# The causal mask of the first attention's scores: a VectorE add on the slot in place of four TensorE matmuls

## The diff under test

The four mask matmuls of a diagonal score step are gone. VectorE adds a table `mask_columns` (128 x 128, fp32, -1e30 below the diagonal), broadcast over the two heads, to the 128 x 2 x 128 block of the slot in place; it waits for the fill, and ScalarE's exponential of that step waits for it through a new semaphore. In VectorE's order the add stands where the score step stands in the list of steps. The mask of the row maxima stays on TensorE.

```diff
 INCREMENTS = {
+    "score_masked": lambda s: 1 if s[0] == "score" and s[4] >= 4 * s[3] else 0,
...
                         for h in range(2):
                             last = nc.tensor.matmul(sl[:, h, a:], one_row[rows_of[h]], less[rows_of[h], q],
-                                                    start=False, stop=not diagonal)
-                        if diagonal:
-                            last = add_mask(sl[:, :, a:a + P], const["mask_k"])
+                                                    start=False, stop=True)
...
                         act.wait_ge(filled, after("filled", step))
+                        if kt >= 4 * c:
+                            act.wait_ge(score_masked, after("score_masked", step))
...
+                    if INCREMENTS["score_masked"](step):
+                        c, kt = step[3:]
+                        dve.wait_ge(filled, after("filled", step))
+                        a = first(c, kt)
+                        block = slot_of(step)[:, :, a:a + P]
+                        nc.vector.tensor_tensor(block, block, const["mask_columns"][:, None, :].broadcast_to([P, 2, P]),
+                                                ALU.add).then_inc(score_masked, 1)
...
-        "mask_k": halves(np.tril(np.full((P, P), masked), -1)),
+        "mask_columns": np.tril(np.full((P, P), masked), -1).astype(f),
```

More of the change, by code:

```diff
@@ L355, in attention_a @@
         max_done = s.sem("max_done")
+        score_masked = s.sem("score_masked")
         row_loaded = s.sem("max_rows_loaded")
@@ L473, in _ @@
                         q = slice(c * CW + a, (c + 1) * CW)
-                        diagonal = kt >= 4 * c
                         for n_part, (k_part, q_part) in enumerate(((hi, hi), (lo, hi), (hi, lo))):
@@ L1922, in finish @@
         return self.tiles
-CONST_NAMES = ("centre", "mean", "ones", "ident", "eps", "causal", "ident_halves", "neg_ident_bf", "mask_q", "mask_k", "zeros_bf")
+CONST_NAMES = ("centre", "mean", "ones", "ident", "eps", "causal", "ident_halves", "neg_ident_bf", "mask_q", "mask_columns", "zeros_bf")
 def build(nc, dram, out):
@@ L2103, in shape_constants @@
         "ident_halves": halves(np.eye(P)), "neg_ident_bf": (-np.eye(P)).astype(b),
-        "mask_q": halves(np.triu(np.full((P, P), masked), 1)), "mask_k": halves(np.tril(np.full((P, P), masked), -1)),
+        "mask_q": halves(np.triu(np.full((P, P), masked), 1)), "mask_columns": np.tril(np.full((P, P), masked), -1).astype(f),
         "zeros_bf": np.zeros((P, 2 * P), b),
```

## The computation

```python
att = jnp.einsum('bhqd,bhkd->bhqk', q, k) * jnp.asarray(scale, x.dtype)
mask = jnp.tril(jnp.ones((t, t), dtype=bool))
att = jnp.where(mask[None, None], att, jnp.asarray(-jnp.inf, x.dtype))
att = jax.nn.softmax(att, axis=-1)
y = jnp.einsum('bhqk,bhkd->bhqd', att, v)
y = y.transpose(0, 2, 1, 3).reshape(b, t, H * VD)
return y @ W_out.T + b_out
```

## Where the time went without the edit

| | before |
|---|---|
| median of 3 runs | 2628.45 us |
| the profiled execution, its own time | 2632.17 us |
| its span in the trace | 2630.2 us |
| mean granted TensorE clock, share of full speed | 0.959 |
| busy in the span: PE, DVE, ACT, POOL | 89%, 71%, 62%, 41% |
| slot instructions of the first attention, first and last start | 30.6 us, 1020.8 us after the span's start |

### Profiler output for the unedited kernel

One profiled execution on the slowest core, in us unless ns is written; L12 is line 12 of the kernel. 1 busy time (PEld: TensorE's weight loads), 2 busy tenths in 40 slices (PEclk: granted clock), 3 DMA queues, 4 the chain that ended last, 5 costly groups with the idle time before them and its releaser, 6 DMA issues. The chain is left out here.

```text
span 2630.2 us, 35092 instructions
## 1 busy us (share of the span) xinstructions
PE 2336.9 (89%) x13635; PEld 880.7 (33%) x13635; DVE 1863.9 (71%) x1618; ACT 1620.0 (62%) x1974; POOL 1078.0 (41%) x436
## 2 busy tenths in 40 slices
PE   4999999999999998885999999999999999997787
PEld 2444444444444443431222222222222222222353
DVE  4554546464555551543899999999999999996565
ACT  2333333333343334544999999999999999994533
POOL 1576767676776765000232323323323323322201
PEclk7899999999999998997999999999999999998889
DMA  2010101000010102003111120110110110110000
GB/s 87 13 33 6 37 10 30 17 22 17 23 25 14 33 2 80 6 0 76 24 17 14 15 29 13 16 17 13 28 17 13 16 17 13 17 14 17 0 2 17
DMA packets 214598, 56.65 MB, mean 22 GB/s; under 512 B 197025, under 2 KB 209057, under 8 KB 213793
## 3 DMA queue, kind: packets, MB, share of 16 engines
q1 hardware_dynamic: 213568, 54.21, 10.4%
q10 hardware_dynamic: 864, 0.20, 0.0%
HBM read 29.05 MB, written 4.19 MB: 13 GB/s over the span
## 5 line engine op out<-in xcount | busy, mean ns | idle before, releaser
L895 POOL TENSOR_TENSOR hs_exps<-hs_exps,hs_r_total 128x2560 f32<-128x2560 f32 x64 | 361.4, 5648 | 841.2 <-ACT hs_r_total L1047 841.2
L550 ACT ACTIVATE aa_probs<-aa_slot 128x1024 f32<-128x1024 f32 (+1 forms) x320 | 286.5, 895 | 521.0 <-PE aa_slot L481 300.0
L578 POOL TENSOR_TENSOR aa_den<-aa_den,aa_probs 128x1024 f32<-128x1024 f32 (+3 forms) x264 | 533.2, 2020 | 98.6 <-ACT aa_probs L550 76.7
L1029 ACT ACTIVATE hs_rounded<-hs_slot 128x1024 bf16<-128x1024 f32 x512 | 487.7, 1067 | 17.9 <-PE hs_slot L952 17.8
L1037 ACT ACTIVATE hs_exps<-hs_slot 128x1024 f32<-128x1024 f32 x512 | 476.6, 1050 | 21.0 <-PE hs_slot L952 20.2
L1103 DVE TENSOR_TENSOR hs_exps<-hs_exps,hs_total 128x2048 f32<-128x2048 f32 (+1 forms) x192 | 393.6, 2105 | 26.9 <-ACT hs_total L1044 26.9
L642 DVE TENSOR_REDUCE aa_part_max<-aa_slot 128x2 f32<-128x1024 f32 (+3 forms) x288 | 304.4, 1087 | 117.0 <-PE aa_slot L458 74.0
L952 PE MATMUL hs_slot<-l1a_q_stack,l1a_k_tile 48*128 48x512 bf16 x2048 | 354.9, 388 | 23.8 <-DMA l1a_k_tile<-part_scratch 17.3
L944 PE MATMUL hs_slot<-hs_maxima,net_w_neg_ident_bf 128*128 128x512 bf16 x1024 | 288.3, 384 | 72.8 <-DVE hs_maxima L1083 72.8
L494 PE MATMUL aa_acc_y<-aa_probs,aa_values 128*64 128x512 f32 (+3 forms) x1280 | 309.7, 563 | 0.0
L1091 DVE TENSOR_TENSOR hs_part_sums<-hs_exps 128x2048 f32<-128x2048 f32 x128 | 289.8, 2300 | 9.3 <-ACT hs_exps L1037 9.3
(11 more groups left out here) (216 smaller groups left out, 2476.3 us busy)
## 6 DMA issues: line engine op xcount, KB each, us to landing
aa_across_swapped<-aa_across SPq DMA_DIRECT2D x128, 128.0 KB, 2.3
l1a_k_tile<-part_scratch SPq DMA_DIRECT2D x756, 16.0 KB
l0b_w_ff_tw<-in_ff_tw SPq DMA_DIRECT2D x2, 2048.0 KB, 10.8
l1a_v_padded<-l1a_v_by_token SPq DMA_DIRECT2D x256, 16.0 KB, 2.0
part_scratch<-ph_parts SPq DMA_DIRECT2D x8, 384.0 KB, 3.6
l1a_q_stack<-part_scratch SPq DMA_DIRECT2D x48, 64.0 KB
trig_w_trig<-in_trig SPq DMA_DIRECT2D x1, 2048.0 KB, 7.4
aa_weights<-in_aa_pairs SPq DMA_DIRECT2D x8, 192.0 KB, 2.2
```

Of the source, the lines that this page charges most:

```text
L550: nc.scalar.activation(probs_of(step[2:])[:, :, a:], sl[:, :, a:], ACT.Exp, scale=1.0 / 8.0).then_inc(act_read, 1)
L578: nc.gpsimd.tensor_tensor(dst, dst, src, ALU.add).then_inc(added, 1)
L895: nc.gpsimd.tensor_tensor(e, e, rtot[:, None, :].broadcast_to([P, POOL_HEADS, CW]), ALU.mult).then_inc(pool_scaled, 1)
L1029: nc.scalar.activation(rounded[:, g % 2, places(j)], slot[:, no % SLOTS], ACT.Copy).then_inc(read, 1)
```

## A guess before measuring

The prediction took TensorE to bound the first attention. Losses of 1.3 + 1.1 + 1.7 us less a saving of 3.5 gave +0.6 us a pair, +5 us in all: 2633 us, between 2612 and 2652.

## On the chip

Slower: a run takes 0.89% more time than it did.

The kernel after the change takes 2654.66 us (median of 4 runs, 2652.57 to 2655.77) against 2628.14 us (median of 4, 2623.82 to 2632.01). The ratio is 1.0089, 95% interval 1.0076 to 1.0103: slower by 0.9%. The profiled executions differ by 22.9 us (2655.05 against 2632.17).

The account below looks back on a forecast made before the run.

Parts of the forecast that it names:

- TensorE is the limit, and VectorE has room for the work: First attention: TensorE busy 188.6 of 200 us, VectorE 111.4; 128 added adds of 0.42 us, 54 us, fit VectorE's idle time.
- The saving: 128 diagonal steps: removing 512 mask matmuls, 39.2 us busy, gives back 0.22 us each, 28 us or 3.5 us a pair.
- The pair's first step loses 1.3 us: Mask waits behind two maxima; exponential moves from 677.67 to about 681.2, slot frees at 682.3, TensorE loses about 1.3 us.
- The end of the second chunk loses 1.1 us: VectorE's two maxima delay mask, exponential and ScalarE's turn (710.20 to about 711.4); rows reach the next score about 1.1 us late.
- The other delays: VectorE's extra 0.4 us where two maxima share a step, and late exponentials at the last chunk's end: 1.7 us a pair.
- The sum: Over a pair: 1.3 + 1.1 + 1.7 - 3.5 = +0.6 us, +5 us in all, about 2633 us.
- slower by over 0.3%: Whole kernel: the likeliest of three outcomes, chance 0.40, against 0.33 for within 0.3% and 0.27 for faster by over 0.3%.
- The strongest way to the other side: First attention: delays overlap existing waits (TensorE idles about 6%), only 1 us a pair lost, 20 of 28 us remain: 2608 us.

## Afterwards

### Why the direction was right and the size was not

The main cause, first. The change is slower because at four of the sixteen diagonal steps of each pair of heads (the pair's first, the third diagonal step of its second chunk, the first and the last of its fourth) the mask stands in VectorE's in-order list behind long instructions (two maxima of 1.2 us each, one maximum, or the rotation), and TensorE needs that slot soon. The exponential waits for the mask, keeps its PSUM slot, and TensorE, which has only three slots, stands idle: its waits for the exponential went from none to 19.4 us. With these four masks put back on TensorE and the other twelve left on VectorE the kernel took 2622.55 us (ratio to before 0.9968, 0.9956 to 0.9981), where the change with all sixteen had 2654.66 us (1.0089, 1.0076 to 1.0103).

Standing behind long work is not enough by itself. In the kernel after, the mask starts at those four steps 3.70, 1.67, 1.40 and 1.14 us after the start of the row-maximum product, where 0.32 us is the least (means of the middle six pairs). At three of the other twelve it starts late too, by 2.29, 2.11 and 1.23 us (third diagonal step of the fourth chunk, first of the second, last of the first), and there the distance to the next score step is the same to 0.02 us as without any mask.

**TensorE is the limit, and VectorE has room for the work.** Right. With no mask on the scores at all the kernel took 2621.83 us; with 128 VectorE instructions of 0.41 us added at the mask's places, for which neither TensorE nor ScalarE waits, 2622.15 us.

**The saving, put at 0.22 us a diagonal step, 3.5 us a pair, 28 us in all.** This is the step that failed, a term of the sum that was too large. At steps without waits the distance from one score step to the next shrank by 0.13 us, so 128 x 0.13 = 17 us; with the masks left out altogether the attention's stretch of score steps shrank by 13.8 us, or 17.2 without one pair in which a rotation on VectorE took 2.88 us. The forecast's 0.22 us is about the distance from the start of the mask's matmuls to the start of the value product. But before the change the mask's matmuls started 0.12 us after the row-maximum product and the value product 0.23 us after them, 0.35 us in sum; without a mask the value product starts 0.22 us after the row-maximum product. So only 0.13 us came back. And not at every step: from a pair's fifth score step on, four of the twelve diagonal steps got nothing back, eight got 0.12 to 0.13 us, and the pair's first four score steps together 1.1 us, in a place where the granted clock differs from pair to pair. The sum of 2.1 us a pair is 16 x 0.13 by luck.

**The pair's first step loses 1.3 us.** Right. The forecast had the exponential at 681.2 us in the time of the kernel before; it started at 692.97 us in the kernel after, where TensorE's row-maximum product of the same score step runs 11.7 us later than before (688.79 against 677.10), so at 681.3. The next score step started at 694.05 us against 681.01 us, 13.0 us later: 1.3 us more. Against the kernel without masks the first four score steps of a pair lost 1.3 us too, as a mean of the middle six pairs.

**The end of the second chunk loses 1.1 us, through the turn behind the late exponential.** Right. The turn moved from 710.20 to 723.81 us, 13.6 us, where the score step ahead of it (first product 708.08 to 720.68) had moved 12.6: 1.0 us. The first score step of the third chunk came 13.6 us later too (712.81 to 726.43). In both kernels it starts 2.3 us after the transfer of the rows was issued (710.49 and 724.08), so it follows the turn, although the trace of the kernel after names a maximum, over by then, as what it waited for. TensorE itself had lost 0.7 us by then: it waited 0.52 us for the late exponential's slot at 723.96 us. Over the middle six pairs the two steps lost 1.1 us against the kernel without masks.

**The other delays, an estimate of 1.7 us a pair.** The sum of the losses was good: 1.3 + 1.1 + 1.7 = 4.1 us a pair were forecast. Measured, they are 3.7 us (29.8 us over the kernel without masks, by eight pairs), or 4.15 (33.2 us) without that kernel's one disturbed pair. Of the two causes that the forecast named here only one is seen. The last chunk's first and last diagonal steps lost 1.1 and 0.6 us against the kernel without masks (middle six pairs); from a pair's fifth score step on no step but these and the second chunk's last two lost over 0.02 us, so VectorE's extra 0.4 us at steps with two maxima cost nothing. The 1.7 us was an estimate without a working, so that it fits so well is luck.

**The sum.** 4.1 - 3.5 = +0.6 us a pair gave 2633 us. With the same losses and the saving that was there (2.1 us a pair) it is +2.0 us a pair, +16 us; the stretch of score steps grew by 16.0 us (951.2 to 967.2). That the forecast leaned to the slower side rested on 0.6 us between two sums of about 4, and its likeliest single case, slower by over 0.3%, had a chance of 0.40. The range ended at 2652 us, 2.7 us short of the median. What is left of the difference lies behind the first attention, where the program is unchanged: 1609.8 us from the last score step to the end before, 1615.8 us after. In the eight kernels whose traces were read it lay between 1607.5 and 1615.8 us, with no order that follows the changes; why it was long here stays open.

**The strongest way to the other side, that the delays hide in waits that are there already.** It did not happen: TensorE's waits for the maxima were not replaced but grew, in the three largest rows from 33.2 to 41.2 us, and 19.4 us of waits for the exponential came on top.

**Was it the work or the order?** With an instruction that handed over only one column a head, in 0.16 us instead of 0.42, the kernel still took 2645.62 us, 24 us over the kernel without masks, where the change is 33 us over it by the medians. Work without a hand-off cost 0.3 us by the medians (2 us by the ratios). And with all masks on VectorE, only the four critical ones one instruction earlier in its order, the kernel took 2640.50 us, 14 us less than the change by the medians and 11 us by the ratios to before (1.0048 against 1.0089), and TensorE's waits for the exponential fell from 19.4 to 0.3 us. The rest did not come back, because the maxima and the rotation that were pushed behind the mask were then late themselves (TensorE's waits at the fills of the maxima 13.7 to 29.6 us). The largest part of that is one place: a rotation that now starts just after a GpSimd add takes 3.2 us, and the distance between the two score steps around it grew by 17.0 us over the eight pairs, while the rest of the stretch shrank by 25.8 us. So it is shown by a run that these four masks cost nearly all of the loss (back on TensorE, 2622.55 us), and by another that their place in VectorE's order costs 11 to 14 us of it; that the order costs the rest too is read from the traces. Whether another order of VectorE would be free of loss is not shown.

### What to carry to other kernels

When work moves from a full engine to one with idle time, look up two things at each place, not the engine's average load: what stands ahead of it in the new engine's list, and how soon the next engine needs the result. A VectorE that was busy 53% of the stretch before and 58% after did not keep masks from standing behind 1 to 2 us of other work; at four steps in sixteen TensorE then waited for the slot, at three others the slot came back in time. Price a removal by the start-to-start distance of its neighbours with and without it, not by the removed group's own distance. And a move can be made in part: twelve masks on VectorE and four on TensorE gave 2622.55 us, 0.3% below the kernel before.

### What the runs showed of the hardware that was not expected

A VectorE add of two SBUF tiles that began while a GpSimd add or subtraction was running ended only after it, and the same amount with a PSUM operand did not wait for it. The rotation did so in all 149 such cases of the eight traces, 1.1 to 1.2 us after GpSimd's end; where none was running at its start it took 1.21 to 1.23 us. The 128 x 256 add in SBUF did so in 100 of 104 cases; the other four began within 0.02 us of GpSimd's start. The 128 x 256 add in SBUF took 0.41 to 2.61 us, the rotation (128 x 1024) between 1.21 and 3.45 us, while the mask on the slot took 0.415 to 0.433 us in all 128 cases and a reduction of one SBUF tile 0.401 to 0.422 us. The Trainium skill, page "SBUF — State Buffer", section "Who interferes with whom", says that a VectorE instruction with two SBUF inputs contends with a GpSimd instruction that reads SBUF, and that one with at most one SBUF input, outside the 2-port modes, does not. The traces agree in all four operations, where GpSimd's instruction was there first. It is worth knowing when an experiment needs a stand-in for a load: the add in SBUF cost 31 us without any hand-off, the reduction in its place 0.3 us.

The granted clock of the first four score steps of a pair changed from pair to pair in one and the same kernel. In the kernel before, one pair and the next:

```profile
677.10:690.70 13.60, 11.33 (x97) 6.69 (x93) 6.97 (x7) 5.00 (x8) 11.10 (x8) 0.87 0.08 21
...
797.30:812.40 15.10, 12.82 (x95) 7.44 (x93) 6.97 (x7) 4.95 (x8) 11.12 (x8) 0.77 0.08 19
```

The same steps take 1.5 us more at a mean clock of 0.77 than at 0.87. Read by the microsecond, the granted clock goes from 1.00 to 0.50, the lower of its two levels (1.2 and 2.4 GHz), at about 681 us in the first and 801 us in the second, and stays there for some 4 and some 7 us. What TensorE did before was the same in both: it idled for 1.4 and then 0.86 us, waiting for a maximum, and then was busy again. Why the lower level lasted longer in one is not shown. Without any mask two of seven pairs had 1.00 throughout and took 11.9 and 12.0 us. So one step's wait is a poor measure of its cost there, and a mean over pairs is better.
